# Dispatch scatters of a mixture-of-experts layer take turns on two semaphores, two in flight at most

### Which function is being tuned?

```python
x = x + _L0_xcond_ref(cond_1024, ctx_1024, _layernorm(x, axis=-1), ...)   # 3 rounds of slot attention
x = x + _L0_ffn_ref(_layernorm(x, axis=-1), ...)

def _L0_ffn_ref(hidden_states, gate_w, gate_bias, w_gate, w_up, w_down, sh_gate, sh_up, sh_down):
    ...
    tki = jax.lax.top_k(masked, TOPK)[1]                       # 8 of 32 experts, from 4 of 8 groups
    tkw = jnp.take_along_axis(scores, tki, axis=1)
    tkw = tkw / (tkw.sum(-1, keepdims=True) + 1e-20) * SCALE
    combine = (jax.nn.one_hot(tki, E, dtype=tkw.dtype) * tkw[..., None]).sum(1)
    g = jax.nn.silu(jnp.einsum('th,eih->tei', h, w_gate))
    u = jnp.einsum('th,eih->tei', h, w_up)
    routed = jnp.einsum('tei,ehi->th', g * u * combine[:, :, None], w_down)
    sg = jax.nn.silu(h @ sh_gate.T)
    shared = sg * (h @ sh_up.T) @ sh_down.T
    return (routed + shared).reshape(B, S, Hd)
```

### What does the change do?

Before, a dispatch counted on the semaphore of its block and GpSimd issued the next without waiting. Now there are two semaphores in all, dispatches take turns on them, and each waits first until every earlier dispatch on its own semaphore has landed, so that the one before it may still be in flight, and no other. SyncE's waits for whole blocks become waits for the counts of both semaphores. The order of GpSimd's instructions and the data moved are the same.

```diff
+LANES = 2
...
-        dispatched = per_block("dispatched")
+        dispatched = [sem(f"dispatched{i}") for i in range(LANES)]
...
+            def wait_dispatched(blocks):
+                for lane in range(LANES):
+                    sy.wait_ge(dispatched[lane], 16 * (blocks * TQ * TOPK // LANES))
...
                 if g == 0:
                     wait_scattered(-(-OF_FIRST // YGROUP) * YGROUP)
-                    sy.wait_ge(dispatched[2], 16 * TQ * TOPK)
-                    sy.wait_ge(dispatched[3], 16 * TQ * TOPK)
+                    wait_dispatched(NB)
...
                 if n == 0:
                     sy.wait_ge(tables_ready, 3)
-                    sy.wait_ge(dispatched[0], 16 * TQ * TOPK)
-                    sy.wait_ge(dispatched[1], 16 * TQ * TOPK)
+                    wait_dispatched(2)
                 if n == PHASES[0]:
                     sy.wait_ge(tables_ready, 6)
-                    sy.wait_ge(dispatched[2], 16 * TQ * TOPK)
+                    wait_dispatched(3)
                 if n == PHASES[1]:
                     sy.wait_ge(tables_ready, 9)
-                    sy.wait_ge(dispatched[3], 16 * TQ * TOPK)
+                    wait_dispatched(NB)
...
                 for k in (2 * (step % 4), 2 * (step % 4) + 1):
+                    lap, lane = divmod(g * TOPK + k, LANES)
+                    if lap:
+                        gp.wait_ge(dispatched[lane], 16 * lap)
                     gp.indirect_dma_start(
                         out=xrows[:, :], out_offset=bass.IndirectOffsetOnAxis(ap=place_of[:, g, k:k + 1], axis=0),
-                        in_=tokrow[:, g, :], in_offset=None).then_inc(dispatched[i], 16)
+                        in_=tokrow[:, g, :], in_offset=None).then_inc(dispatched[lane], 16)
```

### What did one profiled run look like?

How to read it: one execution, slowest core, us unless ns; L and a number is a source line. 1 busy time by engine, 2 the same in 40 slices (tenths; PEclk the granted TensorE clock), 3 DMA queues, 4 the chain that set the end, 5 groups by cost and what they waited for, 6 DMA issues and landing times.

```text
span 685.7 us, 11789 instructions
## 1 busy us (share of the span) xinstructions
PE 580.9 (85%) x2621; PEld 429.0 (63%) x2621; DVE 445.7 (65%) x2200; ACT 341.6 (50%) x943; POOL 373.7 (55%) x419
## 2 busy tenths in 40 slices
PE   3999988979997899698969999669999988889800
PEld 2648646546764765376558888558888866768600
DVE  6858694974699788784435555335555476777457
ACT  2677778774974563340125555234555534445400
POOL 3523362520154048877777777777777775445600
PEclk9999999987999589787989999988999999989955
DMA  7991000000000014635997667546666778775299
GB/s 272 398 398 79 0 2 0 1 0 0 1 1 0 0 59 167 256 124 181 331 342 236 214 215 228 168 149 227 209 203 210 219 263 283 240 253 182 86 290 299
DMA packets 72561, 116.30 MB, mean 170 GB/s; under 512 B 8731, under 2 KB 57935, under 8 KB 72495
## 3 DMA queue, kind: packets, MB, share of 16 engines
q1 hardware_dynamic: 58143, 72.65, 33.2%
q0 software_dynamic: 13776, 41.83, 16.5%
q10 hardware_dynamic: 576, 1.08, 0.4%
HBM read 61.29 MB, written 54.23 MB: 168 GB/s over the span
## 4 chain that ended last, share of the span: by engine, by line
PE 46%; DVE 17%; DMA 12%; POOL 9%; issue 7%; SPq 5%; ACT 3%; POOLq 0%; DVEq 0%; ACTq 0%
PE ps L1888 12%; PE ps L1548 7%; PE ps L1905 6%; POOL yrows L639 5%; DMA hat<-yrows 4%; DVE tokrow L682 4%; PE ps L1878 3%; PE ps L1572 3%; PE ps L1532 3%; DVE stat L666 2%; DMA tokrow<-yrows 2%; SPq L391 2%; PE ps L1519 2%; PE ps L1559 2%; DMA arena<-yrows 2%
## 5 line engine op out<-in xcount | busy, mean ns | idle before, releaser
L1888 PE MATMUL ps<-arena,mats 128*128 x636 | 172.0, 395 | 12.2 <-ACT mats L1335 11.9
L546 POOL DMA_INDIRECT xrows<-tokrow,place_of x128 | 126.3, 987 | 40.4 <-issue 38.2
L1888 PEld LDWEIGHTS ps<-arena,mats 128*128 128x128 f32 x636 | 113.3, 199 | 23.2 <-issue 13.8
L1198 DVE SCALAR_TENSOR_TENSOR mats<-ps,mats 128x128 f32<-128x128 f32 x159 | 55.7, 350 | 108.0 <-ACT mats L1342 107.7
L639 POOL DMA_INDIRECT yrows<-hatT,mats x89 | 86.8, 976 | 40.3 <-ACT hatT L1349 19.3
L1905 PE MATMUL ps<-arena,mats 128*128 x318 | 98.4, 393 | 0.1
L1342 ACT ACTIVATE mats<-ps 128x128 f32<-128x128 f32 x159 | 44.3, 278 | 78.0 <-PE ps L1888 77.5
L1335 ACT COPY mats<-ps 128x256 f32<-128x256 f32 x159 | 60.1, 378 | 14.2 <-PE ps L1878 13.7
L482 POOL TENSOR_SCALAR var_eps<-variance 128x4 f32<-128x4 f32 x24 | 5.2, 218 | 111.8 <-ACT hat L1277 111.4
L1548 PE MATMUL ps<-arena 97*128 97x257 f32 x192 | 54.0, 442 | 6.2 <-DVE arena L736 6.2
L1277 ACT ACTIVATE hat<-tokrow,total 128x256 f32<-128x256 f32 x96 | 47.6, 500 | 21.5 <-DVE tokrow L747 12.0
(11 more groups left out here) (217 smaller groups left out, 1102.2 us busy)
## 6 DMA issues: line engine op xcount, KB each, us to landing
hat<-xrows SPq DMA_DIRECT2D x81, 160.0 KB, 2.6
rows<-xrows SPq DMA_DIRECT2D x78, 160.0 KB, 2.9
arena<-yrows SPq DMA_DIRECT2D x8, 1024.0 KB, 11.9
arena<-in_experts SPq DMA_DIRECT2D x4, 1920.0 KB, 16.0
xrows<-padrow SPq DMA_DIRECT2D x32, 160.0 KB
xrows<-padrow SPq DMA_DIRECT2D x1, 4960.0 KB, 29.7
arena<-in_experts SPq DMA_DIRECT2D x2, 2304.0 KB, 17.0
hat<-yrows SPq DMA_DIRECT2D x4, 1024.0 KB, 7.3
```

What stands on the lines that cost most here:

```text
L546: gp.indirect_dma_start(out=xrows[:, :], out_offset=bass.IndirectOffsetOnAxis(ap=place_of[:, g, k:k + 1], axis=0), in_=tokrow[:, g, :], in ...
L1198: ve.scalar_tensor_tensor(out=act[u], in0=bank(6 + u)[:, I:2 * I], scalar=own_weight[:, s:s + 1], in1=silu[u], op0=ALU.mult, op1=ALU.mult) ...
L1888: mm = te.matmul(bank(6 + u)[:, 0:2 * I], turned_row[u][:, dc * P:(dc + 1) * P], arena[:, dc * D:(E - 1) * WCOL + (dc + 1) * D][:, bass.ds ...
```

### What were the times without the change?

| | |
|---|---|
| time, median of 3 runs (lowest to highest) | 683.28 us (676.56 to 685.09) |
| the profiled execution, its time / its span | 686.94 us / 685.7 us |
| PE / DVE / ACT / POOL busy | 85% / 65% / 50% / 55% |
| dispatches (POOL, L546) | 128, busy 126.3 us, 987 ns mean |
| result scatters (POOL, L639) | 89 and 40 in the largest groups, 976 and 1011 ns mean |
| first and last dispatch begin | 247.9 us, 454.9 us |
| the chain that ended last, by engine | PE 46%, DVE 17%, DMA 12%, POOL 9%, issue 7%, SPq 5% |

### What was expected?

The prediction took GpSimd's stream of indirect DMAs to bound the kernel, its delay reaching the end nearly whole. Terms of about 6, 4 and 12 us and nearly nothing summed to 22 us, 16 taken: 699 us, between 685 and 715.

### Faster or slower?

Slower: a run takes 4.7% more time than it did.

The changed kernel takes 716.83 us (median of 10 runs, 710.18 to 723.12), the kernel before 683.96 us (10 runs): a ratio of 1.047, with an interval of 1.0422 to 1.0519. The profiled execution took 720.85 us, its span is 719.6 us. It is on the slow side of its kernel's runs, as that of the kernel before is (686.94 us), so the two traces are compared with each other.

What follows compares the result with a forecast made beforehand.

Steps and rivals of the forecast that it cites:

- The four terms of the sum: Losses forecast for the 128 dispatches: about 6, perhaps 4, 12 us and nearly nothing, 22 us in all.
- Which way, and through what: GpSimd's stream of indirect DMAs: what delays it between 248 and 372 us should arrive at the end nearly whole.
- The discount: Some of the 22 us hidden where GpSimd does other work or PE sets the pace, so 16 us taken.
- The first 32 dispatches: The 30 or so dispatches before the 34: lower median landing but single slow landings, a loss of perhaps 4 us.
- The price of a pair in the quiet stretch: Two dispatches on GpSimd: 2.8 us median landing plus about 0.1 us wake, 2.9 us instead of 2.53, 0.18 us more each.
- The forecast's way to no slowdown: Wake hidden in the 0.30 us between instructions, landings near 2.5 us: time stays at 684 us; within 2% had chance 0.42.
- The dispatches to 341 us of the kernel before: 34 dispatches without scatters between them, between 300 and 341 us: 0.18 us more for each, a loss of about 6 us.
- The 24 beside the first tile loads: Dispatches beside fuller DMA engines, landings taken as near 3.43 us: a loss of 0.5 us each, 12 us.
- The last 40: Dispatches with scatters between the pairs, which put two dispatches over 3.8 us apart: a loss of nearly nothing.

### Why was the prediction wrong: the mechanism was right, three terms of the sum were too small, and a discount had little behind it?

The main cause of the slowdown: letting at most two dispatches be in flight makes each wait for the landing of the one two places earlier, which takes longer than the two steps of GpSimd's stream. The last dispatch starts 34.9 us late, and with it the scatters of results and the first gathering, 34.3 us late; the time grew by 32.9 us, from 683.96 to 716.83. With four in flight and all else the same the kernel took 684.69 us, no measurable difference from the kernel before, timed beside it (684.19 us).

The forecast was 699 us, at most 715, from a sum of 22 us of which 16 were taken. The four terms of the sum measured 34.0 us together: 12 us were missing in the terms and 6 went with the discount, which is about the distance from 699 to 716.83.

- **Which way, and through what.** The prediction said that GpSimd's stream of indirect DMAs sets the end, and that its delay arrives there nearly whole. That held in each run: with the waits in the first 64 dispatches alone the stream was 19.1 us late and the time 18.2 us longer; with the waits in the last 64 alone the stream lost 16.5 us, its last dispatch was 11.3 us late, since that execution had begun to dispatch 6.1 us earlier, and the time was 12.8 us longer; with the stream merely slowed by small memsets it was 14.9 us late and the time 12.4 us longer.
- **The discount.** Of the sum of 22 us only 16 were taken, since some would be hidden where GpSimd does other work or TensorE sets the pace. This step failed: 34.9 us of delay gave 32.9 us of time. In the kernel before, from the first dispatch to the scatter that the first gathering waits for, GpSimd's idle time beyond the ordinary 0.30 us between instructions is about 1 us in all, so there was almost no gap in which a delay could vanish; and behind the last dispatch it waited 0.2 us in all beyond these gaps, before and after the change, so TensorE did not set its pace there.
- **The first 32 dispatches.** This term was the furthest off: put at 4 us, for "single slow landings", it lost 9.45. The slow landings were not single. Before the change the median landing was 2.6 us over the stretch to 300 us, but for the nine dispatches between 264 and 280 us, beside the loads of the last experts, it was 5.7 us, with 6.9 at most. With two in flight such landings stop the stream: waits of 3.10, 1.23 and 3.30 us within seven microseconds. The median over the long stretch hid them.
- **The price of a pair in the quiet stretch.** The wake, the time from a landing to the start of the instruction that waits for it, was taken as 0.1 us without a row for it; the chain shows 0.27 us, nearly the whole gap that lay between two instructions anyway. So the gap can't hide behind the wait: a pair takes 2.48 + 0.27 = 2.75 us where it took 2.53, even at the shortest landing. The forecast's way to no slowdown was a wake hidden in that gap and landings near 2.5 us; the landings came in the quiet stretch, the hidden wake did not.
- **The dispatches to 341 us of the kernel before.** Put at 6 us for 34; the 32 of them to dispatch 64 lost 9.36. One median of 2.8 us stood for two kinds of pairs: about 2.75 us in most of the stretch from 300 to 330 us after the change, where the DMA engines' share was 0.32, and 3.3 to 3.6 us beside the padding writes, where it was 0.91 (330 to 345 us).
- **The 24 beside the first tile loads.** 12 us forecast, 11.6 measured, which is in part luck. The term was an even 0.5 us for each dispatch, from a landing of 3.43 us in a later stretch. The pairs took 2.7 to 5.0 us instead, and the three longest (5.02, 4.44 and 4.60 us) lost 6.5 us of the 11.6.
- **The last 40.** Nearly nothing forecast, since scatters put two dispatches over 3.8 us apart; 3.56 us measured, all of it among the first sixteen. Three dispatches there waited 1.06 to 1.42 us: the landings that they waited for took 4.3 to 4.7 us (an estimate from their starts, less the wake). From dispatch 104 on the delay stays at 34.9 to 35.0 us.

The Trainium skill, in "DMA: Bandwidth & Descriptors", section "Anatomy of one DMA — SWDGE (gpsimd) path", gives a fit of 2.0 us plus the bytes at 436 GB/s for a DMA that GpSimd issues and says that most of the fixed part is the receipt of the last write from the target memory; for 160 KB that would be an estimate of 2.4 us by that page. This case's trace agrees for the quiet stretch (2.48 us). The same page's section "Latency and other measured facts" says that HBM's latency grows under load; the trace has landings of 3.0 to 3.3 us beside the padding writes, but no run here shows which part of a landing grew.

What stays open: the 1.9 us by which the two halves' losses of time (31.0 us) fall short of the whole's (32.9 us) lies within the spread of the runs. So do the 2.5 and 3.7 us by which the time grew less than the stream lost with the memsets and with the waits in the last 64 dispatches alone: the intervals of these runs reach 16.0 and 17.8 us, over losses of 14.9 and 16.5. Which traffic made the three long pairs beside the first tile loads is not known.

### What carries over to other kernels?

A limit on transfers in flight delays the issuing stream at each transfer whose landing plus the wake takes longer than that many steps. Here two steps (2.53 us) were shorter than even the shortest pair (about 2.75 us), and the limit of two cost 32.9 us. Four steps (5.06 us) were shorter than only a few landings, 6 of 128 dispatches waited for one, 5.1 us in all, and the limit of four cost nothing measurable. Price such a wait stretch by stretch, with the landings of the traffic that runs beside it, since a median over a long stretch hides a cluster of landings of 5 to 7 us. And where the issuing engine runs back to back up to a transfer that the end waits for, count its delay nearly whole.

### What did the runs show of the hardware that was not expected?

In this trace an indirect DMA on GpSimd that waits for a semaphore begins 0.27 us after the landing that releases it: waiting does not use up the 0.30 us that lie between two unhindered ones. In the quiet stretch a landing took 2.48 us with at most two in flight, which is the minimum of 2.5 us that it had without a limit.
